# Two-layer transformer block on one NeuronCore: how the second layer's stacked q and k parts are cut into DMAs

## The chip, the cores and the metric

The kernel runs on one core of a Trainium2 chip. The metric is the device time of one execution in microseconds (us), lower is better; of several runs the median counts. The core's engines run side by side and meet only at semaphores: PE (TensorE, matrix products; PEld is its weight load), DVE (VectorE), ACT (ScalarE), POOL (GpSimd), and SP (SyncE), which here does nothing but wait and issue DMAs. "SPq" in a row is SP issuing one; the transfer itself runs later on the core's 16 DMA engines. A wait on SP holds back every DMA that stands behind it in SP's program.

## The reference

Two layers over x (2 batches of 512 tokens, 128 features, 16 heads of 8 features). The change touches the causal self-attention of the second layer only:

```
B, L, _ = x.shape
nx = _ln(x, ln1_scale, ln1_bias)
qkv = nx @ W_qkv
q, k, v = (_heads(qkv[..., i * D_MODEL:(i + 1) * D_MODEL], B, L) for i in range(3))
causal = jnp.tril(jnp.ones((L, L), jnp.bool_))[None, None]
ctx = _attend(q, k, v, causal)     # softmax(q k^T / sqrt(8)) v, per head
attn = jnp.transpose(ctx, (0, 2, 1, 3)).reshape(B, L, D_MODEL) @ W_self_out
x = x + attn
```

Ahead of it stands the whole first layer (quantised self-attention, cross-attention, gated feed-forward), and after it cross-attention and a feed-forward of the second layer.

## The kernel before, in words

**Parts and products.** q and k of the second layer are fp32. So that TensorE can form q k^T from bf16 operands, each is split into three bf16 parts, high, middle and low, whose sum is the fp32 value. The product of a head is then nine products of parts, each over the head's 8 features. The kernel puts the nine side by side on the contraction axis: `q_st` and `k_st` are tiles of 128 partitions by 2 x 16 x 512 columns (batch, head, token), and partitions 0 to 71 (`DATA` = 9 x 8) hold, for each of the nine products, the 8 feature rows of one part of q and of one part of k. One matmul over 72 partitions then gives a head's scores. Partitions 72 to 74 (`ROWS` = 75) hold three rows of ones in `k_st`, and in `q_st` the negated row maximum of each token, itself in three parts; with them one matmul of 75 partitions gives the scores already shifted.

**How the rows get there.** The projection leaves q^T with feature rows in the order head, feature. The stack needs, for each feature, all heads one after another in the free direction. SP therefore writes each part to a scratch tensor in HBM (`scr_q`, `scr_k`, 128 KB a part; `by_head` reorders the rows, 16 x 8 x 512 in the rows of order below) and reads it back as rows of 8192 bf16 values, that is 16 KB per partition. Per batch: three parts of q are written, and five slots of k (high, middle, low, high, middle again), then three DMAs of 24 partitions read all three parts of q into partitions 0, 24 and 48 (L359), and three more read slots u to u+2 of k into the same partitions (L365). Each of them moves 384 KB. For each batch all writes are issued first, in the order in which ACT and POOL make the parts (high: L711, middle: L716, low: L509), SP then waits until all writes of q have landed, issues the three reads of q, waits for the writes of k and for the end of the first layer's attention (`a_pv`), and issues the three reads of k. After both batches comes one DMA that broadcasts the ones into `k_st` (L370).

**Who waits for it.** Batch 1's stack is used first. While the DMAs run, PE and DVE find batch 0's row maxima from fp32 operands, without the stack (`max_unit`, PE L1148 and L1151, DVE L1650). Then DVE makes the three parts of the shift (L1703 to L1709), PE transposes them (`shift_T`, L1179), and only then PE waits for `s_stk` of q1 and k1 and runs `max_scores` for four heads of batch 1 (PE L1172 with the mask L1174, three filler matmuls L1225 after each head; DVE takes the maxima, L1692, of 16 tiles). Next PE waits for the last of these maxima, for q0 and k0, for the ones, and for batch 0's shift rows (`m_row`; ACT L729, SP L375 and L377), and enters the main loop over 32 heads (`scores_T` L1193, ACT exp L736 to L740, `pv1` L1208). Everything up to the output hangs on that loop.

SP's issue order is the order of the code; there is no planner. ACT issues eight tiny DMAs at the start and no others.

Of the kernel before, what the change touches and what calls it, by code (L numbers as in the profile page):

```python
# [24 lines left out]
BF16 = mybir.dt.bfloat16  # L25
# [5 lines left out]
P = 128  # L31
B, N, M = 2, 512, 77
H, DH = 16, 8
# [11 lines left out]
HV = 8  # L45
BIG = 1.0e30
PARTS = 3
DATA = PARTS * PARTS * DH
ROWS = DATA + PARTS

# [29 lines left out]
def build(nc, ins, out):  # L80
    ctx = ExitStack()
    with ctx:
# [3 lines left out]
        def sem(name):  # L86
            return ctx.enter_context(nc.semaphore(name))
# [16 lines left out]
        headmask4 = sb("headmask4", [P, G4])  # L104
        ones_k = sb("ones_k", [PARTS, N], BF16)
        ones_row = sb("ones_row", [1, P])
# [21 lines left out]
        q_st = sb("q_st", [P, B * H * N], BF16)  # L128
        k_st = sb("k_st", [P, B * H * N], BF16)
        k_z = k_st[:].rearrange("p (b t g n) -> p b t g n", b=B, t=G4, g=G4)  # L130
        q4 = q_st[:, 0:B * G4 * N].rearrange("p (b t n) -> p b t n", b=B, t=G4)
        kparts = q_st[:, B * G4 * N:B * (G4 + PARTS) * N].rearrange("p (b t n) -> p b t n", b=B, t=PARTS)
        zeros = sb("zeros", [P, N], BF16)
# [37 lines left out]

        qp, kp = ([t[:, (3 * w) * N // 2:(3 * w + 3) * N // 2].bitcast(BF16).rearrange("p (t n) -> p t n", t=PARTS)
                   for t in (share[:], arena[:, 0:3 * N])] for w in range(2))
# [15 lines left out]
        ps = ctx.enter_context(nc.psum_tensor("ps", [P, 8, N], F32))  # L189

        scr_i = nc.dram_tensor("scr_i", [B, 1 + PARTS, P, N], BF16, kind="Internal").ap()
        scr_q = nc.dram_tensor("scr_q", [B, PARTS, P, N], BF16, kind="Internal").ap()
        scr_k = nc.dram_tensor("scr_k", [B, 2 * PARTS - 1, P, N], BF16, kind="Internal").ap()
        scr_m = nc.dram_tensor("scr_m", [B, PARTS * H, N], BF16, kind="Internal").ap()


# [19 lines left out]
        a_scores, a_max, a_exp, a_rec, a_scaled, a_quant, a_T, a_evac, a_pv = (sem("a_" + n) for n in  # L216
            ["scores", "max", "exp", "rec", "scaled", "quant", "T", "evac", "pv"])
# [17 lines left out]
        s_hi, s_r, s_mid, s_lo, s_v, s_ones, y_q, s_raw, s_k1 = (sem("s_" + n) for n in  # L235
            ["hi", "r", "mid", "lo", "v", "ones", "yq", "raw", "k1"])
        k_ones = sem("k_ones")
        k_head4 = sem("k_head4")
        s_scr, k_scr = ([sem(n + str(b)) for b in range(B)] for n in ["s_scr", "k_scr"])
        s_stk = {n + str(b): sem("s_stk_" + n + str(b)) for n in "qk" for b in range(B)}  # L240

        m_scores, m_max, m_chain, m_parts, m_T, m_Ts, m_scr, m_row = (sem("m_" + n) for n in
# [36 lines left out]
        def _(sp):  # L279
# [62 lines left out]
            fill(1)  # L342
            place(1)

            def by_head(t):
                return t.rearrange("(d h) n -> h d n", d=DH)

            for b in range(B):
                for p, made in enumerate((s_hi, s_mid, s_lo)):
                    sp.wait_ge(made, 2 * b + 1)  # L350
                    sp.dma_start(by_head(scr_q[b, p]), qp[b][:, p, :]).then_inc(s_scr[b], 16)
                    sp.wait_ge(made, 2 * b + 2)
                    sp.dma_start(by_head(scr_k[b, p]), kp[b][:, p, :]).then_inc(k_scr[b], 16)
                    if p + PARTS < 2 * PARTS - 1:
                        sp.dma_start(by_head(scr_k[b, p + PARTS]), kp[b][:, p, :]).then_inc(k_scr[b], 16)
                sp.wait_ge(s_scr[b], 16 * PARTS)
                for u in range(PARTS):
                    at = PARTS * u * DH
                    sp.dma_start(q_st[at:at + PARTS * DH, b * H * N:(b + 1) * H * N],  # L359
                                 scr_q[b].rearrange("t (d h) n -> (t d) (h n)", d=DH)).then_inc(s_stk["q%d" % b], 16)  # L360
                sp.wait_ge(k_scr[b], 16 * (2 * PARTS - 1))
                sp.wait_ge(a_pv, 2 * B * H)
                for u in range(PARTS):
                    at = PARTS * u * DH
                    sp.dma_start(k_st[at:at + PARTS * DH, b * H * N:(b + 1) * H * N],  # L365
                                 scr_k[b, u:u + PARTS].rearrange("t (d h) n -> (t d) (h n)", d=DH))\
                        .then_inc(s_stk["k%d" % b], 16)

            sp.wait_ge(k_ones, 1)
            sp.dma_start(k_st[DATA:ROWS, :].rearrange("t (h n) -> t h n", n=N),  # L370
                         ones_k[:].unsqueeze(1).to_broadcast([PARTS, B * H, N])).then_inc(s_ones, 16)

            for b in range(B):
                sp.wait_ge(m_Ts, b + 1)
# [462 lines left out]
        def _(pe):  # L837
# [138 lines left out]
            for p in range(PARTS):  # L976
                t = mm(ps[:, 5, :], place_k[:, DH * (PARTS - p):DH * (PARTS - p) + P], kparts[0:32, 0, p, :],
                       start=(p == 0), stop=(p == PARTS - 1))
# [249 lines left out]
            for _ in range(FILL_WAIT):  # L1228
                mm(ps[:, 0, :], vi[:, 0:P], vi[:, feat(0)], start=True, stop=True)
            shift_T(0)  # L1230
            pe.wait_ge(s_stk["q1"], 16 * PARTS)
            pe.wait_ge(s_stk["k1"], 16 * PARTS)
            for i in range(H, H + AHEAD):
                max_scores(i, range(NB))
                keep_busy(FILL)
            pe.wait_ge(m_max, UNITS0 + NB * AHEAD)
            pe.wait_ge(s_stk["q0"], 16 * PARTS)
            pe.wait_ge(s_stk["k0"], 16 * PARTS)
            pe.wait_ge(s_ones, 16)
            pe.wait_ge(m_row, 16)  # L1240
            for i in range(B * H):
# [567 lines left out]
```

## Time and profile before

| | us |
|---|---|
| median of 3 runs | 458.72 (456.45 to 459.36) |
| the profiled execution, its own time | 456.91 |
| its span, first to last instruction | 455.2 |
| PE busy | 344.5 (76%) |
| DVE busy | 319.5 (70%) |
| ACT busy | 257.2 (57%) |
| POOL busy | 137.6 (30%) |
| queue q1 (nearly all of SP's DMAs) | 17.89 MB, 15.2% of 16 engines' span |

The shares are means over stages with different limits. The change lies in the stretch from about 254 to 307 us of the span. A DMA share of 0.75 means that 12 of the 16 DMA engines had a packet under way. DMA packets count in the stretch in which they start, so that a stretch of under a microsecond can show a share over 1 or too low.

### The profile page before, as it was taken

What the parts mean: (1) busy time and instruction counts of PE and PEld (TensorE: products, weight loads), DVE (VectorE), ACT (ScalarE), POOL (GpSimd) and SP (SyncE); (2) the same over time, 40 slices, a digit from 0 to 9 for tenths busy, and PEclk for the clock granted to TensorE, in tenths of its full rate; (3) what the DMA queues carried; (4) which work ended last, traced back from release to release, by engine and by line L of the source; (5) the groups of instructions that cost most, each with busy time, mean ns of one, the idle gap of its engine ahead of it and who ended that gap; (6) DMA issues with size and microseconds to landing.
All of it is one profiled execution on the core that took longest, in us unless ns stands there. A gap on an engine that the chain in (4) does not pass through costs nothing.

```text
span 455.2 us, 9181 instructions
## 1 busy us (share of the span) xinstructions
PE 344.5 (76%) x3265; PEld 215.6 (47%) x3265; DVE 319.5 (70%) x599; ACT 257.2 (57%) x571; POOL 137.6 (30%) x187
## 2 busy tenths in 40 slices
PE   3687777778867861546679777989989997789686
PEld 1244445545544550334536543445545554556564
DVE  4698998899999968989555637787760306756440
ACT  2386886697858822566643330015558783777542
POOL 4056666578765752323400530000000000000000
PEclk9798998798988865755799978999999999999999
DMA  7418431000000000000000377720000000000001
GB/s 200 127 51 273 139 96 24 0 2 1 2 0 1 2 1 0 0 1 1 0 2 1 88 181 177 134 40 0 1 2 10 1 2 0 1 1 1 1 1 46
DMA packets 16506, 18.41 MB, mean 40 GB/s; under 512 B 1404, under 2 KB 15918, under 8 KB 16174
## 3 DMA queue, kind: packets, MB, share of 16 engines
q1 hardware_dynamic: 16452, 17.89, 15.2%
q8 instruction: 26, 0.43, 0.4%
q14 instruction: 12, 0.10, 0.1%
q10 hardware_dynamic: 16, 0.00, 0.0%
HBM read 9.43 MB, written 3.77 MB: 29 GB/s over the span
## 4 chain that ended last, share of the span: by engine, by line
PE 42%; DVE 30%; issue 12%; ACT 9%; POOL 5%; DVEq 1%; ACTq 0%; POOLq 0%
DVE nmax L1479 7%; PE ps L1208 4%; PE ps L1193 4%; PE ps L1101 3%; ACT arena L592 3%; DVE nm L1650 3%; PE ps L849 3%; DVE share L1492 3%; DVE xmax L1570 3%; PE ps L1172 2%; PE ps L1148 2%; DVE xhat L1402 2%; PE ps L942 2%; PE ps L1288 2%; PE ps L1346 2%
## 5 line engine op out<-in xcount | busy, mean ns | idle before, releaser
L432 POOL TENSOR_SCALAR share<-arena,prec 128x512 f16<-128x512 f32 x128 | 90.5, 707 | 59.8 <-ACT prec L584 53.6
L592 ACT ACTIVATE arena<-ps,nmax 128x512 f32<-128x512 f32 x128 | 86.9, 684 | 34.0 <-DVE nmax L1479 33.6
L1479 DVE TENSOR_REDUCE nmax<-ps 128x2 f32<-128x1024 f32 x64 | 77.8, 1215 | 7.2 <-PE ps L942 6.8
L419 POOL TENSOR_TENSOR rstd<-vareps,neghalf 128x4 f32<-128x4 f32 x12 | 12.1, 1012 | 197.9 <-DVE vareps L1395 197.8
L942 PE MATMUL ps<-k_st,q_st 128*128 128x512 bf16 x128 | 50.6, 423 | 11.0 <-ACT arena L592 9.1
L955 PE MATMUL ps<-ident,share 128*128 128x128 f16 x512 | 44.3, 237 | 5.9 <-POOL share L432 4.9
L1492 DVE TENSOR_SCALAR share<-ps 128x1024 bf16<-128x1024 f16 x64 | 43.4, 678 | 2.6 <-PE ps L955 2.4
L955 PEld LDWEIGHTS ps<-ident,share 128*128 128x128 f16 x512 | 37.1, 107 | 16.8 <-issue 7.6
L967 PE MATMUL ps<-vi,share 128*128 128x8 bf16 x512 | 23.2, 169 | 17.5 <-DVE share L1492 16.5
L1692 DVE TENSOR_REDUCE nm<-ps 128x128 f32 (+1 forms) x64 | 28.4, 487 | 9.8 <-PE ps L1174 9.6
L736 ACT ACTIVATE arena<-ps 128x512 f32<-128x512 f32 x32 | 19.2, 600 | 24.6 <-PE ps L1195 24.3
L1650 DVE TENSOR_REDUCE nm<-ps 128x4 f32<-128x512 f32 (+3 forms) x16 | 23.5, 1490 | 12.3 <-PE ps L1151 12.2
L1570 DVE TENSOR_REDUCE xmax<-ps 128x16 f32<-128x1232 f32 x16 | 22.9, 1433 | 12.6 <-PE ps L1278 10.8
L967 PEld LDWEIGHTS ps<-vi,share 128*128 128x128 bf16 x512 | 19.1, 100 | 25.1 <-DVE share L1492 24.6
L1418 DVE TENSOR_TENSOR x<-ps,x 128x512 f32<-128x512 f32 x12 | 8.3, 690 | 31.5 <-PE ps L875 17.3
L1193 PE MATMUL ps<-q_st,k_st 75*128 75x512 bf16 (+3 forms) x128 | 30.1, 301 | 0.3 <-ACT arena L738 0.3
L942 PEld LDWEIGHTS ps<-k_st,q_st 128*128 128x128 bf16 x128 | 12.6, 102 | 30.5 <-ACT arena L592 24.4
L485 POOL TENSOR_TENSOR arena<-arena,xrec 128x1232 f32<-128x1232 f32 x8 | 17.9, 2248 | 27.9 <-DVE xrec L1584 27.9
L592 ACT ACTIVATION_READ_ACCUMULATOR arena<-ps,nmax 128x1 f32 x128 | 25.4, 198 | 0.0
L1004 PE MATMUL ps<-ident,x 128*77 128x128 f16 x128 | 13.6, 288 | 14.7 <-ACT x L648 14.7
L1195 PE MATMUL ps<-mask_kq,identb 128*128 128x128 bf16 x128 | 23.8, 219 | 0.0
L1575 DVE TENSOR_TENSOR arena<-ps,xmax 128x1232 f32<-128x1232 f32 x16 | 23.1, 1442 | 0.8 <-ACT arena L784 0.3
(205 smaller groups left out, 701.2 us busy)
## 6 DMA issues: line engine op xcount, KB each, us to landing
q_st<-scr_q SPq DMA_DIRECT2D x6, 384.0 KB
k_st<-scr_k SPq DMA_DIRECT2D x6, 384.0 KB
k_st<-zeros SPq DMA_DIRECT2D x1, 2048.0 KB, 10.6
k_st<-zeros SPq DMA_DIRECT2D x1, 1536.0 KB, 8.0
scr_i<-q_st SPq DMA_DIRECT2D x2, 384.0 KB, 2.6
scr_k<-share SPq DMA_DIRECT2D x5, 128.0 KB, 2.4
scr_k<-arena SPq DMA_DIRECT2D x5, 128.0 KB, 7.0
x<-in_x SPq DMA_DIRECT2D x2, 256.0 KB, 2.9
```

The lines of the kernel that those rows point to most:

```text
L432: w = pool.tensor_scalar(p16[:, r, j, q, :], pexp[:, r, j, q, :], prec[:, j, q:q + 1], H16, ALU.mult, ALU.add)
L592: nc.scalar.activation(pexp[:, r, j, q, :], ps[:, 2 * j + q, :], ACT.Exp, bias=nmax[:, j, q:q + 1], accum_out=psums[:, j, q:q + 1]).then_i ...
L942: mm(ps[:, 2 * j + q, :], q4[:, b, t, at:at + P], k_z[:, b, t, g, :], start=True, stop=True).then_inc(a_scores, 1)
L955: t = pe.transpose(bank16(4 + j)[:, at:at + P], p16[:, i % 2, j, q, k * P:(k + 1) * P], ident16[:])
L967: t = mm(ps[:, 6 + b, at:at + DH], pT[:, j, q, k, :], vi[:, w:w + DH], start=(k == 0), stop=(k == NB - 1))
L1193: mm(ps[:, bank, at:at + n], k_st[0:ROWS, i * N + k * P:i * N + (k + 1) * P], q_st[0:ROWS, i * N + k * P:(i + 1) * N], start=True, stop=False)
L1195: t = mm(ps[:, bank, at:at + P], identb[:], mask_kq[:], start=False, stop=True)
L1479: nc.vector.tensor_reduce(nmax[:, j, :], ps[:, 2 * j:2 * j + 2, :], AX.X, ALU.max, negate=True)\
L1492: ts(pT[:, j], bank16(4 + j), H16, 255.0, ALU.subtract, ALU.min).then_inc(a_evac, 1)
L1570: nc.vector.tensor_reduce(xmax[:].rearrange("p (k h) -> p k h", k=4), s_view, AX.X, ALU.max)\
L1650: nc.vector.tensor_reduce(nm0[:, q, g, :], ps[:, bank:bank + 4, 0:(q + 1) * P], AX.X, ALU.max, negate=True)\
L1692: nc.vector.tensor_reduce(nmflat[:, bass.ds(i + (NB - 1) * H * b + H * q, 1)], ps[:, q % banks, 0:(q + 1) * P], AX.X, ALU.max, negate=True)\
```

## The change

The nine products are put into another order on the partitions and read in other pieces. `q_st` now holds, by blocks of 16 partitions, (high, middle), (middle, low), (low, high), (high, middle), and in the last 8 partitions low; `k_st` holds (high, middle) three times, then (low, low), then low. These are the same nine pairs. Per batch five DMAs fill `q_st` and five `k_st`: four of 16 partitions (256 KB) and one of 8 (128 KB) each. The scratch has four slots each for q and k (q: high, middle, low, high; k: high, middle, low, low), so that eight writes of 128 KB per batch remain. The reads that need only high and middle parts (`q_early`, `k_early`) stand ahead of those that need a low part (`q_late`, `k_late`) in SP's program, but all ten reads stand behind all eight writes of the batch. The broadcast of the ones moves ahead of both batches, and with it a first wait for `a_pv`. PE waits for five landings in place of three on each `s_stk`.

```diff
@@ -45,6 +45,7 @@
 HV = 8
 BIG = 1.0e30
 PARTS = 3
+STACKS = 5
 DATA = PARTS * PARTS * DH
 ROWS = DATA + PARTS
 
@@ -189,8 +190,8 @@
         ps = ctx.enter_context(nc.psum_tensor("ps", [P, 8, N], F32))
 
         scr_i = nc.dram_tensor("scr_i", [B, 1 + PARTS, P, N], BF16, kind="Internal").ap()
-        scr_q = nc.dram_tensor("scr_q", [B, PARTS, P, N], BF16, kind="Internal").ap()
-        scr_k = nc.dram_tensor("scr_k", [B, 2 * PARTS - 1, P, N], BF16, kind="Internal").ap()
+        scr_q = nc.dram_tensor("scr_q", [B, PARTS + 1, P, N], BF16, kind="Internal").ap()
+        scr_k = nc.dram_tensor("scr_k", [B, PARTS + 1, P, N], BF16, kind="Internal").ap()
         scr_m = nc.dram_tensor("scr_m", [B, PARTS * H, N], BF16, kind="Internal").ap()
 
 
@@ -236,7 +237,8 @@
             ["hi", "r", "mid", "lo", "v", "ones", "yq", "raw", "k1"])
         k_ones = sem("k_ones")
         k_head4 = sem("k_head4")
-        s_scr, k_scr = ([sem(n + str(b)) for b in range(B)] for n in ["s_scr", "k_scr"])
+        q_early, q_late, k_early, k_late = ([sem(n + str(b)) for b in range(B)]
+                                            for n in ["q_early", "q_late", "k_early", "k_late"])
         s_stk = {n + str(b): sem("s_stk_" + n + str(b)) for n in "qk" for b in range(B)}
 
         m_scores, m_max, m_chain, m_parts, m_T, m_Ts, m_scr, m_row = (sem("m_" + n) for n in
@@ -342,33 +344,48 @@
             fill(1)
             place(1)
 
+            sp.wait_ge(k_ones, 1)
+            sp.wait_ge(a_pv, 2 * B * H)
+            sp.dma_start(k_st[DATA:ROWS, :].rearrange("t (h n) -> t h n", n=N),
+                         ones_k[:].unsqueeze(1).to_broadcast([PARTS, B * H, N])).then_inc(s_ones, 16)
+
             def by_head(t):
                 return t.rearrange("(d h) n -> h d n", d=DH)
 
+            def stack(dst, b, row, src):
+                sem_ = s_stk[("q" if dst is q_st else "k") + str(b)]
+                sp.dma_start(dst[row:row + src.shape[0] * DH, b * H * N:(b + 1) * H * N],
+                             src.rearrange("t (d h) n -> (t d) (h n)", d=DH)).then_inc(sem_, 16)
+
             for b in range(B):
-                for p, made in enumerate((s_hi, s_mid, s_lo)):
-                    sp.wait_ge(made, 2 * b + 1)
-                    sp.dma_start(by_head(scr_q[b, p]), qp[b][:, p, :]).then_inc(s_scr[b], 16)
-                    sp.wait_ge(made, 2 * b + 2)
-                    sp.dma_start(by_head(scr_k[b, p]), kp[b][:, p, :]).then_inc(k_scr[b], 16)
-                    if p + PARTS < 2 * PARTS - 1:
-                        sp.dma_start(by_head(scr_k[b, p + PARTS]), kp[b][:, p, :]).then_inc(k_scr[b], 16)
-                sp.wait_ge(s_scr[b], 16 * PARTS)
-                for u in range(PARTS):
-                    at = PARTS * u * DH
-                    sp.dma_start(q_st[at:at + PARTS * DH, b * H * N:(b + 1) * H * N],
-                                 scr_q[b].rearrange("t (d h) n -> (t d) (h n)", d=DH)).then_inc(s_stk["q%d" % b], 16)
-                sp.wait_ge(k_scr[b], 16 * (2 * PARTS - 1))
+                sp.wait_ge(s_hi, 2 * b + 1)
+                sp.dma_start(by_head(scr_q[b, 0]), qp[b][:, 0, :]).then_inc(q_early[b], 16)
+                sp.wait_ge(s_hi, 2 * b + 2)
+                sp.dma_start(by_head(scr_k[b, 0]), kp[b][:, 0, :]).then_inc(k_early[b], 16)
+                sp.wait_ge(s_mid, 2 * b + 1)
+                sp.dma_start(by_head(scr_q[b, 1]), qp[b][:, 1, :]).then_inc(q_early[b], 16)
+                sp.wait_ge(s_mid, 2 * b + 2)
+                sp.dma_start(by_head(scr_k[b, 1]), kp[b][:, 1, :]).then_inc(k_early[b], 16)
+                sp.dma_start(by_head(scr_q[b, 3]), qp[b][:, 0, :]).then_inc(q_late[b], 16)
+                sp.wait_ge(s_lo, 2 * b + 1)
+                sp.dma_start(by_head(scr_q[b, 2]), qp[b][:, 2, :]).then_inc(q_late[b], 16)
+                sp.wait_ge(s_lo, 2 * b + 2)
+                for at in (2, 3):
+                    sp.dma_start(by_head(scr_k[b, at]), kp[b][:, 2, :]).then_inc(k_late[b], 16)
+                sp.wait_ge(q_early[b], 32)
+                stack(q_st, b, 0, scr_q[b, 0:2])
+                stack(q_st, b, 48, scr_q[b, 0:2])
+                sp.wait_ge(k_early[b], 32)
                 sp.wait_ge(a_pv, 2 * B * H)
-                for u in range(PARTS):
-                    at = PARTS * u * DH
-                    sp.dma_start(k_st[at:at + PARTS * DH, b * H * N:(b + 1) * H * N],
-                                 scr_k[b, u:u + PARTS].rearrange("t (d h) n -> (t d) (h n)", d=DH))\
-                        .then_inc(s_stk["k%d" % b], 16)
-
-            sp.wait_ge(k_ones, 1)
-            sp.dma_start(k_st[DATA:ROWS, :].rearrange("t (h n) -> t h n", n=N),
-                         ones_k[:].unsqueeze(1).to_broadcast([PARTS, B * H, N])).then_inc(s_ones, 16)
+                for row in (0, 16, 32):
+                    stack(k_st, b, row, scr_k[b, 0:2])
+                sp.wait_ge(q_late[b], 32)
+                stack(q_st, b, 16, scr_q[b, 1:3])
+                stack(q_st, b, 32, scr_q[b, 2:4])
+                stack(q_st, b, 64, scr_q[b, 2:3])
+                sp.wait_ge(k_late[b], 32)
+                stack(k_st, b, 48, scr_k[b, 2:4])
+                stack(k_st, b, 64, scr_k[b, 2:3])
 
             for b in range(B):
                 sp.wait_ge(m_Ts, b + 1)
@@ -1228,14 +1245,14 @@
             for _ in range(FILL_WAIT):
                 mm(ps[:, 0, :], vi[:, 0:P], vi[:, feat(0)], start=True, stop=True)
             shift_T(0)
-            pe.wait_ge(s_stk["q1"], 16 * PARTS)
-            pe.wait_ge(s_stk["k1"], 16 * PARTS)
+            pe.wait_ge(s_stk["q1"], 16 * STACKS)
+            pe.wait_ge(s_stk["k1"], 16 * STACKS)
             for i in range(H, H + AHEAD):
                 max_scores(i, range(NB))
                 keep_busy(FILL)
             pe.wait_ge(m_max, UNITS0 + NB * AHEAD)
-            pe.wait_ge(s_stk["q0"], 16 * PARTS)
-            pe.wait_ge(s_stk["k0"], 16 * PARTS)
+            pe.wait_ge(s_stk["q0"], 16 * STACKS)
+            pe.wait_ge(s_stk["k0"], 16 * STACKS)
             pe.wait_ge(s_ones, 16)
             pe.wait_ge(m_row, 16)
             for i in range(B * H):
```

How SP's program reads around the change. The engine is SP; each row is a DMA with its destination, its source and its shape, and in brackets the semaphores for which SP waits ahead of it. `scr_q<-share` and `scr_q<-arena` are the writes of parts of batch 0 and of batch 1. The rows are of the kernel before, from the last writes of batch 0 to the ones:

```order
L351 DMA scr_q<-share 16x8x512 [waits s_lo]
L353 DMA scr_k<-share 16x8x512 [waits s_lo]
L359 DMA q_st<-scr_q 24x8192 [waits s_scr0]
L359 DMA q_st<-scr_q 24x8192 x2
L365 DMA k_st<-scr_k 24x8192 [waits a_pv,k_scr0]
L365 DMA k_st<-scr_k 24x8192 x2
...
L351 DMA scr_q<-arena 16x8x512 [waits s_lo]
L353 DMA scr_k<-arena 16x8x512 [waits s_lo]
L359 DMA q_st<-scr_q 24x8192 [waits s_scr1]
...
L370 DMA k_st<-ones_k 3x32x512 [waits k_ones]
```

The same engine and place in the changed kernel, batch 1 from its last writes on (batch 0 reads the same with 0 for 1 and `share` for `arena`):

```order
L371 DMA scr_q<-arena 16x8x512 [waits s_lo]
L374 DMA scr_k<-arena 16x8x512 [waits s_lo]
L374 DMA scr_k<-arena 16x8x512
L357 DMA q_st<-scr_q 16x8192 [waits q_early1]
L357 DMA q_st<-scr_q 16x8192
L357 DMA k_st<-scr_k 16x8192 [waits a_pv,k_early1]
L357 DMA k_st<-scr_k 16x8192 x2
L357 DMA q_st<-scr_q 16x8192 [waits q_late1]
L357 DMA q_st<-scr_q 16x8192
L357 DMA q_st<-scr_q 8x8192
L357 DMA k_st<-scr_k 16x8192 [waits k_late1]
L357 DMA k_st<-scr_k 8x8192
```

Six reads of 24 rows have become eight of 16 and two of 8; one write of the low parts that stood between others (the second k slot, L355) now stands last (L374).

Still on SP, the place of the ones in the changed kernel: behind the last reads of the first layer's attention and ahead of the first write of batch 0.

```order
L321 DMA k_st<-scr_i 8x4x512
L349 DMA k_st<-ones_k 3x32x512 [waits a_pv,k_ones]
L362 DMA scr_q<-share 16x8x512 [waits s_hi]
L364 DMA scr_k<-share 16x8x512 [waits s_hi]
```

The broadcast has moved from the end of the second layer's stack to its head; no instruction of PE, DVE, ACT or POOL has moved.

## Rows read from the trace of the kernel before

**Rows 1.** The page: TensorE clock (tenths), DMA share (tenths) and GB/s in 40 slices.

```profile
PEclk9798998798988865755799978999999999999999
DMA  7418431000000000000000377720000000000001
GB/s 200 127 51 273 139 96 24 0 2 1 2 0 1 2 1 0 0 1 1 0 2 1 88 181 177 134 40 0 1 2 10 1 2 0 1 1 1 1 1 46
```

**Rows 2.** Timeline around 300 us: start, us, what [idle before <-releaser].

```profile
299.23 0.40 PE L1179 MATMUL ps<-identb,nmp 128*48 128x128 bf16 x4 [1.21 <-DVE nmp L1709]
300.01 0.22 PE L1172 MATMUL ps<-k_st,q_st 72*128 72x128 bf16 x1 [0.38 <-issue]
300.43 6.47 DVE L1692 TENSOR_REDUCE nm<-ps 128x128 f32 x16 [1.26 <-PE ps L1174]
300.79 0.81 PE L1225 MATMUL ps<-qi,vi 128*128 128x512 bf16 x3
...
306.96 0.23 PE L1172 MATMUL ps<-k_st,q_st 72*128 72x128 bf16 x1 [0.50 <-DVE nm L1692]
```

**Rows 3.** Timeline of SP: the DMAs that it issues, start and us of issuing.

```profile
260.08 0.61 SPq L353 DMA_DIRECT2D scr_k<-share  x1
261.83 1.13 SPq L359 DMA_DIRECT2D q_st<-scr_q  x3
263.07 1.26 SPq L365 DMA_DIRECT2D k_st<-scr_k  x3
268.89 0.52 SPq L351 DMA_DIRECT2D scr_q<-arena  x1
...
273.83 0.60 SPq L353 DMA_DIRECT2D scr_k<-arena  x1
280.11 1.11 SPq L359 DMA_DIRECT2D q_st<-scr_q  x3
281.31 1.23 SPq L365 DMA_DIRECT2D k_st<-scr_k  x3
282.59 0.90 SPq L370 DMA_DIRECT2D k_st<-ones_k  x1
300.28 0.32 SPq L375 DMA_DIRECT2D scr_m<-nmT  x1
302.94 0.24 SPq L377 DMA_DIRECT2D q_st<-scr_m  x1
```

**Rows 4.** The DMA view: issues by line, count, size of each.

```profile
q_st<-scr_q SPq DMA_DIRECT2D x6, 384.0 KB
k_st<-scr_k SPq DMA_DIRECT2D x6, 384.0 KB
...
k_st<-zeros SPq DMA_DIRECT2D x1, 2048.0 KB, 10.6
...
q_st<-scr_i SPq DMA_DIRECT2D x12, 32.0 KB
k_st<-scr_i SPq DMA_DIRECT2D x12, 32.0 KB
```

**Rows 5.** Stretches: us, busy us of each engine, PEclk, DMA share, GB/s.

```profile
43.00:49.00 6.00, 4.58 (x57) 2.65 (x54) 4.78 (x8) 4.01 (x13) 3.63 (x6) 0.96 1.09 348
264.55:269.40 4.85, 4.85 (x20) 2.87 (x18) 0.00 (x0) 2.34 (x4) 0.37 (x1) 0.56 0.76 162
282.00:297.00 15.00, 14.02 (x121) 6.23 (x121) 12.64 (x9) 0.00 (x0) 0.00 (x0) 1.00 0.76 132
69.50:71.00 1.50, 0.84 (x17) 0.67 (x15) 1.50 (x4) 1.07 (x3) 1.18 (x2) 0.94 0.57 74
298.50:299.00 0.50, 0.00 (x0) 0.00 (x0) 0.43 (x3) 0.00 (x0) 0.00 (x0) 1.00 0.13 31
```

**Rows 6.** The same view: where the stack's traffic starts, pauses and ends.

```profile
262.00:262.50 0.50, 0.50 (x4) 0.45 (x3) 0.50 (x3) 0.00 (x0) 0.00 (x0) 0.50 0.02 6
262.50:263.00 0.50, 0.35 (x2) 0.00 (x0) 0.50 (x2) 0.11 (x1) 0.00 (x0) 0.50 1.14 393
277.00:281.00 4.00, 4.00 (x32) 1.56 (x27) 2.43 (x3) 0.00 (x0) 0.00 (x0) 0.75 0.56 189
297.00:298.50 1.50, 1.02 (x5) 0.29 (x3) 1.43 (x3) 0.00 (x0) 0.00 (x0) 1.00 0.33 69
```

**Rows 7.** The same view: the granted clock after a stretch with little PE work.

```profile
275.60:279.00 3.40, 3.40 (x26) 1.62 (x23) 1.23 (x3) 0.00 (x0) 0.00 (x0) 0.50 0.65 193
272.00:275.60 3.60, 1.12 (x20) 0.52 (x12) 2.70 (x2) 0.00 (x0) 1.52 (x2) 1.00 0.94 212
```

**Rows 8.** Timeline of PE: the same work at the half and at the full clock.

```profile
276.41 1.66 PE L1148 MATMUL ps<-arena 32*128 32x384 f32 x8
...
284.32 0.93 PE L1148 MATMUL ps<-arena 32*128 32x384 f32 x8 [0.19 <-DVE nm L1650]
```

**Rows 9.** Timeline of POOL: the ones are made.

```profile
166.71 0.30 POOL L451 MEMSET ones_k<- 3x256 f32 x1
```

## The prediction

> **What bounds the kernel now.** I read the page first, for the place of the stack's traffic: apart from the loads at the start, the DMA engines work only in the 23rd to 27th of 40 slices, about 250 to 307 us, and there at 0.7 and not at their full share [rows 1]. TensorE's clock is at its full level from the 26th slice on. Then the timeline around 300 us [rows 2]. PE transposes the shift from 299.23 to 299.63, as soon as DVE has made it, and then starts `max_scores` of batch 1 only at 300.01. The 0.38 us between are put down to "issue", which means that no engine is named; what stands there in the code is the wait for the landings of q1 and k1. So the two paths that meet here are nearly even: DVE's maxima and shift of batch 0 allow a start at 299.6, the DMAs one at 300.0. From there DVE takes 16 maxima in 6.47 us without a gap, and at 306.96 the main loop begins. What delays 300.0 delays the end of the kernel by as much, since everything behind it is a chain of PE, ACT and DVE. What brings q1 and k1 earlier gains at most 0.4 us, because DVE's path is next.
>
> Third, SP's timeline and the DMA view, for how the stack gets there [rows 3, 4]. Batch 0's last write is issued at 260.08, its reads from 261.83, and packets flow from the stretch 262.5 to 263.0 on [rows 6], about 1.0 us after the issue. Batch 1's writes are issued from 268.89 to 273.83, but they share the queue with batch 0's reads, and SP sees them landed only at 280.11. So the chain is: reads of batch 0, writes of batch 1, reads of batch 1, landing. It is a chain of DMA throughput, and the rate of the reads decides it.
>
> **What one read costs.** A read of 24 rows is 384 KB [rows 4], 393,216 bytes. In 264.55 to 269.40 hardly anything but batch 0's reads runs: 162 GB/s at a share of 0.76, that is 12 of 16 engines, two rows for each [rows 5]. One read takes 393,216 / 162,000 = 2.43 us. In batch 1 it is 132 GB/s at the same share, 2.98 us. Two readings of this rate are possible. (a) It belongs to the engines: 162 / 12 = 13.5 GB/s each. (b) It belongs to the partitions written: 162 / 24 = 6.8 GB/s each. The rows speak for (b). When the zeros are written over all 128 partitions, 16 engines move 348 GB/s, 21.8 each [rows 5], so an engine can do much more than 13.5. When the first layer's pieces of 8 partitions queue up, 74 GB/s flow at a share of 0.57, 9.3 per partition, and the ones, 3 partitions, reach 31 GB/s [rows 5]: the fewer partitions, the lower the total, whatever the engines could do.
>
> Under (b) the cost of a read of full 16 KB rows doesn't depend on how many rows it has: each partition takes its 16,384 bytes in 2.43 us, beside the others. Six reads per batch cost 14.6 us now; ten will cost 24.3 us, for the same bytes. Under (a) 16 rows go to 16 engines, one row each, half of what an engine does in a read of 24, so 1.21 us; ten take 12.1 us, which is shorter than now.
>
> The Trainium skill has a rule here (SBUF — State Buffer, "Door 1: The DMA port swizzle"): DMA bandwidth goes with how many of 16 ports the written partitions reach, four neighbouring partitions sharing one. By it, 24 rows reach six ports and 16 rows four, and at its figure of 27.2 GB/s a port I estimate 163 GB/s and 109 GB/s, or 2.4 us for either read. By that rule, the trace agrees with 162 GB/s; batch 1's 132 is below it. Its page DMA: Bandwidth & Descriptors ("Why a DMA increments its semaphore by 16 and not by 1") lets the row count choose the engines, 12 for 24 rows and 16 for 16, which by itself would favour the change; the sum by it alone is that of (a).
>
> **The sum, part by part.**
> - Writes: eight of 128 KB before and after, no byte changed. One of batch 0's moves to the end: the last write, issued at 260.08 for 0.61 us, gets a second behind it, so SP is free at 261.3. The early parts have landed by then, so the first read goes out about 0.5 us sooner than at 261.83, and packets flow from 262.3.
> - Reads of batch 0: 10 x 2.43 = 24.3, to 286.6. That is about 9 us later than now (262.8 + 14.6 = 277.4).
> - Batch 1's writes behind them, to its first read packet: now from 277.4 to 281.1, 3.7 us [rows 3, 6]. The early reads need only four of the eight writes, so part of the landing time is hidden behind the late ones; I take 3.2, to 289.8. This is all that "early" buys: no read runs ahead of a write in the queue.
> - Reads of batch 1: 24.3 at batch 0's rate, to 314.1. I take that rate for both, because the new reads alternate between distant blocks of partitions; batch 1's own 2.98 stays as a bound.
> - Landing: now 281.1 + 6 x 2.98 = 299.0, and PE starts at 300.0, so 1.0. q1 and k1 have landed at 315.1.
> - PE then starts `max_scores` 15.1 us later than at 300.01. SP's longer issuing (ten reads instead of six) lies under the transfers.
> - The clock. PE has nothing to do for 15 us. After 272.0 to 275.6, in which PE worked 1.12 of 3.60 us, the granted clock was 0.50 (1.2 GHz) from 275.6 to 279.0 [rows 7], and the same eight products took 1.66 us instead of 0.93 [rows 8]. The four heads of batch 1 cost DVE 1.62 us each and PE about 1.4 at the full level, by the 1.43 us from 300.01 to 301.44 (0.81 of it the fillers) [rows 2]. At half the clock PE needs some 2.8 and becomes the slower, 1.2 a head. With two heads or a little less in such a stretch: 2.0 us.
> - The ones: made at 166.71 [rows 9] and sent then, in a time without DMA traffic [rows 1]. They leave the tail of the stack, where they hold three engines until about 302 and the shift rows of batch 0 behind them (SP L375 to L377, 2.7 us apart [rows 3]). Worth nothing: DVE's maxima end at 306.9 and cover the shift rows. With PE waiting until 315 those rows are in long before.
> - Batch 0's stack, used 7 us after batch 1's, lands near 287.6: covered by 27 us.
>
> Sum: 456.9 (the profiled execution's own time) + 15.1 + 2.0 = 474.0. The median of the runs is 458.72, 1.8 above that execution; the runs spread over 2.9, so I leave 474.
>
> **Bounds.** Low rate: batch 0 at 2.43 and batch 1 at 2.98 gives a landing at 320.6, 20.6 late, 479.5 with the clock. High rate: 9.3 GB/s a partition, as in the reads of 8 partitions, is 1.77 us a read; landing at 262.3 + 17.7 + 3.2 + 17.7 + 1.0 = 301.9, 1.9 late, 459 to 460. The wait is gone altogether below (299.6 - 266.5) / 20 = 1.66 us a read. I stay with 2.43, since the reads of 24 rows have the same rows of 16 KB, the same tiles and the same source, while the pieces of 8 partitions move 4 KB a partition and each follows on other partitions.
>
> **Rivals.**
> 1. The engines set the rate, (a). Landing at 262.3 + 12.1 + 3.2 + 12.1 + 1.0 = 290.7, nine us before DVE's path is ready; the wait goes, 0.4 us are gained: 456.5 on the profiled execution, about 458 against the median. Not slower. For it: 16 engines instead of 12. Against it: 348 GB/s over 128 partitions. Chance 0.16. It decides for itself at 1.66 us a read.
> 2. Blocks overlap in part: an engine that is through with one block goes on to other partitions while its neighbours are not, as the pieces of 8 partitions seem to do. Reads of 1.7 to 2.2 us, landing at 301 to 310.5: 459 to 469. Chance 0.22.
> 3. Batch 1's reads are slow as they are now, or slower: 477 to 485. Chance 0.13.
> 4. Gain of over 1%: would need batch 0's maxima on DVE to move, which nothing here does. 0.01.
>
> **Numbers.** The forecast, a landing at 311 to 318 and 470 to 477, has 0.48. The low end of the range cuts off rival 1, the high end the last of rival 3: 460 to 481. A measurement of this kernel can tell about 1% from no change; within 1% (to 463.3) fall rival 1 and a part of rival 2, 0.22 together; faster 0.01, slower 0.77.
>
> **What would show it.** PE idle between L1179 and the first L1172, to about 315. Reads of 16 rows with all 16 engines busy (share near 1.0) at about 109 GB/s; under (a) 216 GB/s. Batch 1's first read issued near 288.7, not 280. Granted clock at 0.5 after L1172 starts. I am wrong if k1 lands by 299.6, and the size is wrong if a stretch of reads shows far from 109 GB/s.

## The result, and the profile after

| | before | after |
|---|---|---|
| median of 4 runs | 458.18 us (456.45 to 459.36) | 469.96 us (468.35 to 471.93) |
| the profiled execution | 456.91 | 468.35 |
| its span | 455.2 | 466.6 |

The changed kernel is slower: ratio 1.0262, 95% interval 1.0202 to 1.0323. The direction and the path were as forecast, and the size was a little smaller than the 474. (The median before is of four runs here; the 458.72 above is of three of them.)

The page after, the answer to [rows 1]:

```profile
PEclk9798998798979855756899789959999999999989
DMA  7319430000000000000000898910000000000001
GB/s 206 117 48 282 140 83 13 0 2 1 2 1 1 1 10 0 1 0 1 1 2 22 155 112 170 119 19 0 1 2 10 1 2 0 1 1 1 1 1 45
```

The DMA share in the stack's stretch is 0.8 to 0.9 where it was 0.7, yet taken together the slices move no more than before: more engines are busy at a lower rate each. The clock has one new slice near the half level, the 27th.

The timeline of the changed kernel around 300 us, the answer to [rows 2] (start, us, what, [idle before <-releaser]):

```profile
299.20 0.41 PE L1196 MATMUL ps<-identb,nmp 128*48 128x128 bf16 x4 [1.21 <-DVE nmp L1726]
308.11 0.27 PE L1189 MATMUL ps<-k_st,q_st 72*128 72x128 bf16 x1 [8.50 <-issue]
...
317.13 0.23 PE L1189 MATMUL ps<-k_st,q_st 72*128 72x128 bf16 x1 [0.50 <-DVE nm L1709]
```

DVE and PE are through with batch 0's shift at 299.6 as before; then PE stands for 8.50 us instead of 0.38. The code has only the wait for q1 and k1 there. From the first product to the main loop it takes 9.02 us instead of 6.95.

SP's timeline after, the answer to [rows 3]:

```profile
261.25 1.07 SPq L357 DMA_DIRECT2D q_st<-scr_q  x2
...
285.32 1.25 SPq L357 DMA_DIRECT2D q_st<-scr_q  x2
286.67 1.29 SPq L357 DMA_DIRECT2D k_st<-scr_k  x3
288.00 1.25 SPq L357 DMA_DIRECT2D q_st<-scr_q  x3
289.29 0.67 SPq L357 DMA_DIRECT2D k_st<-scr_k  x2
300.26 0.30 SPq L392 DMA_DIRECT2D scr_m<-nmT  x1
308.24 0.24 SPq L394 DMA_DIRECT2D q_st<-scr_m  x1
```

Batch 1's first read is issued 5.2 us later than at 280.11. The last two rows show something that the forecast overlooked: the 48 KB of shift rows go to HBM in a write issued at 300.26, and SP sees it landed only at 308.24, since it stands behind the reads in the queue. Before, that took 2.7 us.

Stretches of the changed kernel in which only reads of 16 rows run, batch 0 and batch 1, the answer to [rows 5], then the wait and the time after it (us, busy us of the engines, PEclk, DMA share, GB/s):

```profile
265.75:274.39 8.64, 5.75 (x35) 3.16 (x33) 2.76 (x2) 3.60 (x6) 4.49 (x4) 0.83 1.02 121
289.41:297.85 8.44, 7.83 (x64) 3.39 (x63) 7.25 (x5) 0.00 (x0) 0.00 (x0) 1.00 1.02 124
...
303.20:313.40 10.20, 5.07 (x22) 2.86 (x24) 3.88 (x8) 0.00 (x0) 0.00 (x0) 0.52 0.14 22
```

All 16 engines are busy (1.02), and they move 121 and 124 GB/s together where 12 moved 162 and 132. A read of 16 rows is 262,144 bytes: 2.17 and 2.11 us.

Each 16 KB row is one packet in the trace, with its own start and duration, so the forecast's sum can be held against it term by term. The packets of batch 0's reads run from 262.5 to 283.1, those of batch 1's from 286.3 to 306.5, and PE starts 1.6 us behind the last one.

**Where 11.4 us came from.** PE starts 8.1 us later (308.11 against 300.01). The halved clock adds 2.07 (9.02 against 6.95). That makes 10.2, and so late is the next landmark, the residual add at the end of the attention (359.78 before, 370.01 after). The rows are DVE's timeline, before and after:

```profile
359.78 0.69 DVE L1418 TENSOR_TENSOR x<-ps,x 128x512 f32<-128x512 f32 x1 [6.34 <-PE ps L875]
370.01 0.69 DVE L1435 TENSOR_TENSOR x<-ps,x 128x512 f32<-128x512 f32 x1 [6.34 <-PE ps L892]
...
436.75 0.69 DVE L1418 TENSOR_TENSOR x<-ps,x 128x512 f32<-128x512 f32 x1 [2.81 <-PE ps L875]
448.20 0.69 DVE L1435 TENSOR_TENSOR x<-ps,x 128x512 f32<-128x512 f32 x1 [4.03 <-PE ps L892]
```

Another 1.2 arise at the end of the kernel, where the clock is at about half again (0.54), which it was not in the profiled execution before:

```profile
443.20:446.50 3.30, 3.15 (x7) 1.86 (x8) 0.94 (x3) 0.91 (x3) 0.00 (x0) 0.54 0.00 0
```

456.9 + 8.1 + 2.1 + 1.2 = 468.3. The last term is not the change's: in the trace of experiment 4, which is the kernel before with only the ones moved, the clock has a longer such stretch at the same place of the program (0.57 from 431 to 439), and in that of experiment 8, a changed kernel, it has none (1.00 from 440 to the end).

```profile
431.00:439.00 8.00, 6.86 (x22) 4.33 (x22) 2.60 (x9) 3.00 (x5) 0.00 (x0) 0.57 0.00 0
```

So 10.2 us are explained by the change, and 1.2 vary from execution to execution.

### The profile page after: what moved, and what is told of

Read it like the earlier page. It is cut to its first block, busy times and chain, and to the rows that moved or that the text cites. A ratio compares the mean times of both kernels' runs of the same rounds, so it can differ in the third digit from the quotient of the medians.

```text
span 466.6 us, 9164 instructions
## 1 busy us (share of the span) xinstructions
PE 342.7 (73%) x3239; PEld 217.5 (47%) x3265; DVE 320.1 (69%) x599; ACT 257.3 (55%) x571; POOL 137.6 (29%) x187
## 4 chain that ended last, share of the span: by engine, by line
PE 37%; DVE 29%; issue 12%; ACT 8%; DMA 7%; POOL 4%; DVEq 1%; SPq 1%; ACTq 0%; POOLq 0%
DVE nmax L1496 8%; PE ps L1225 4%; PE ps L1210 3%; DMA q_st<-scr_q 3%; PE ps L1118 3%; DMA scr_q<-arena 3%; DVE share L1509 3%; PE ps L866 3%; DVE xmax L1587 2%; PE ps L1189 2%; ACT arena L609 2%; DVE xhat L1419 2%; PE ps L1363 2%; PE ps L1305 2%; PE ps L959 2%
## 5 line engine op out<-in xcount | busy, mean ns | idle before, releaser
L959 PE MATMUL ps<-k_st,q_st 128*128 128x512 bf16 x108 | 43.4, 424 | 15.4 <-ACT arena L609 13.5
L984 PE MATMUL ps<-vi,share 128*128 128x8 bf16 x512 | 23.2, 169 | 17.5 <-DVE share L1509 16.5
L1189 PE MATMUL ps<-k_st,q_st 72*128 72x128 bf16 (+1 forms) x64 | 17.9, 323 | 10.0 <-issue 8.5
```

Of the source, the lines that this page charges most:

```text
L959: mm(ps[:, 2 * j + q, :], q4[:, b, t, at:at + P], k_z[:, b, t, g, :], start=True, stop=True).then_inc(a_scores, 1)
L984: t = mm(ps[:, 6 + b, at:at + DH], pT[:, j, q, k, :], vi[:, w:w + DH], start=(k == 0), stop=(k == NB - 1))
L1189: mm(ps[:, bank, 0:n], q_st[0:DATA, i * N + q * P:i * N + n], k_st[0:DATA, i * N:i * N + n], start=True, stop=False)
```

## The experiments

All ratios are against runs of the kernel before on the same chip.

**1. The same reads on other partitions.** Each 16-row read goes to every fourth partition of the first 64, for q and k alike.

```diff
-                sp.dma_start(dst[row:row + src.shape[0] * DH, b * H * N:(b + 1) * H * N],
+                rows = slice(row, row + DH) if row == 64 else slice(row // 16, 64, 4)
+                sp.dma_start(dst[rows, b * H * N:(b + 1) * H * N],
```

> The changed kernel with the same ten reads per batch, the same rows, engines and order; only the partitions differ. Each read of 16 rows writes every fourth partition of the first 64 (block u takes u, u+4, ..., u+60) instead of 16 neighbours; the read of 8 rows stays on 64 to 71. q and k are permuted alike, so the products are the same. Theory 1 (neighbouring partitions share a path, and four engines on four neighbours wait for each other): a read of 16 rows takes 1.1 to 1.3 us instead of 2.16, a batch some 14 us instead of 20.5, batch 1's stack has landed by 295 and PE no longer waits after its shift transposes: 456 to 459 us. Theory 2 (each partition takes its 16 KB at a rate of its own, as the prediction worded it): nothing changes, 468 to 472. Theory 3 (a read has a fixed price whatever it writes): nothing changes either.

Measured: 457.98 us, ratio 0.9986 (0.9943 to 1.0028): the whole loss is gone. Its timeline of PE at the wait, and two stretches of reads:

```profile
300.08 0.40 PE L1197 MATMUL ps<-identb,nmp 128*48 128x128 bf16 x4 [1.20 <-DVE nmp L1727]
300.41 0.23 PE L1190 MATMUL ps<-k_st,q_st 72*128 72x128 bf16 x1
```

```profile
263.50:269.00 5.50, 5.46 (x20) 3.07 (x20) 0.37 (x1) 2.23 (x4) 0.24 (x1) 0.60 0.98 200
279.00:285.00 6.00, 5.85 (x44) 2.60 (x42) 4.44 (x3) 0.00 (x0) 0.00 (x0) 0.79 1.03 219
```

The same 16 engines move 200 to 219 GB/s, 1.2 to 1.3 us a read, and PE goes from the transposes straight on. So the number of reads, their order, the engines and the bytes are not by themselves what made the change slow. What did is that the 16 rows of one read are neighbours. This also rules out the prediction's wording of its reading (b): a partition has no fixed rate of its own.

**2. Only the cut.** The layout, bytes and order of before, every read of 24 rows split into 16 and 8 (and PE's counts doubled).

```diff
-                    sp.dma_start(q_st[at:at + PARTS * DH, b * H * N:(b + 1) * H * N],
-                                 scr_q[b].rearrange("t (d h) n -> (t d) (h n)", d=DH)).then_inc(s_stk["q%d" % b], 16)
+                    for t0, t1 in ((0, 2), (2, 3)):
+                        sp.dma_start(q_st[at + t0 * DH:at + t1 * DH, b * H * N:(b + 1) * H * N],
+                                     scr_q[b, t0:t1].rearrange("t (d h) n -> (t d) (h n)", d=DH))\
+                            .then_inc(s_stk["q%d" % b], 16)
```

> The kernel before with its own layout, bytes and order; each read of 24 rows is cut into one of 16 and one of 8 rows, so that twelve reads per batch take the place of six. Theories 1 to 3 of the run spread16: each of the twelve costs 2.0 to 2.2 us, 25 us per batch; batch 1's stack lands at 262.8 + 25 + 3.5 + 25 + 1.2 = 317 to 318, and the kernel takes 476 to 480 us. Rival (the engines set the rate, 13.5 GB/s each): 12 x 1.21 = 14.5 us, as before, 458 us.

Measured: 485.07 us, ratio 1.0618 (1.0525 to 1.0711). The direction is as expected, but it is 5 to 9 us slower than that. Its timeline of PE, and two stretches of the reads:

```profile
322.56 0.27 PE L1175 MATMUL ps<-k_st,q_st 72*128 72x128 bf16 x1 [23.18 <-issue]
```

```profile
266.00:274.00 8.00, 4.20 (x37) 2.67 (x39) 3.99 (x3) 3.01 (x5) 4.49 (x4) 0.93 0.94 66
298.00:306.00 8.00, 0.40 (x4) 0.24 (x4) 0.82 (x4) 1.87 (x2) 0.00 (x0) 0.68 0.92 66
```

At a share of 0.94 only 66 GB/s flow, and a packet of 16 KB takes up to 4.1 us there, where it took 1.1 to 1.3 in batch 0 of the kernel before. The reads of batch 0 last 28.2 us from first to last packet and those of batch 1 27.4, instead of the 25 that I had expected. An 8-row read occupies only half of the engines; that the alternation brings the halves out of step is my reading of it, not shown by this run. Experiment 6 looks at one such read ahead of others.

**3. PE kept busy during the wait.**

```diff
             shift_T(0)
+            for _ in range(34):
+                mm(ps[:, 0, :], vi[:, 0:P], vi[:, feat(0)], start=True, stop=True)
             pe.wait_ge(s_stk["q1"], 16 * STACKS)
```

> The changed kernel with 34 filler matmuls of 512 columns (about 7.3 us) on PE between its shift transposes and its wait for batch 1's stack; nothing waits for them. If the 9.0 us from the first product to the main loop (6.95 before) are the price of the halved clock after the idle time, the clock stays at its full level there, the stretch takes 7.0 us again and the kernel gets 2 us faster, 466 to 468 us against 470 in the median. If something else lengthened it, such as the late shift rows, it stays at 470.

Measured: 465.09 us, ratio 1.0154 (1.0073 to 1.0234), against 1.0262 without the fillers. The intervals overlap, and the median is 4.9 us lower where I had expected 2, so the trace has to decide what the clock is worth. Timeline and stretch:

```profile
298.42 7.51 PE L1249 MATMUL ps<-vi 128*128 128x512 bf16 x33
306.95 0.22 PE L1189 MATMUL ps<-k_st,q_st 72*128 72x128 bf16 x1 [1.02 <-issue]
```

```profile
307.00:314.00 7.00, 6.38 (x45) 3.34 (x47) 6.47 (x16) 0.00 (x0) 0.00 (x0) 1.00 0.03 7
```

The clock stays at 1.00, DVE takes the 16 maxima in 6.47 us without a gap, as in [rows 2], and the main loop starts 6.95 us after the first product. The 2.07 us are the price of the clock; the late shift rows have no part in them, since SP sent them on just as late here (at 307.09). The rest of the 4.9 us is not explained: in this execution PE started 1.16 us earlier (306.95 against 308.11), because the first read of the stack was issued earlier (259.43 against 261.25), which is ahead of the fillers and so not their doing.

**4. Only the ones early.** The kernel before, with the broadcast at the place that it has in the changed kernel.

```diff
             place(1)
+            sp.wait_ge(k_ones, 1)
+            sp.wait_ge(a_pv, 2 * B * H)
+            sp.dma_start(k_st[DATA:ROWS, :].rearrange("t (h n) -> t h n", n=N), ...).then_inc(s_ones, 16)
...
-            sp.wait_ge(k_ones, 1)
-            sp.dma_start(k_st[DATA:ROWS, :].rearrange("t (h n) -> t h n", n=N), ...).then_inc(s_ones, 16)
```

> The kernel before with one part of the change: the broadcast of the ones is moved ahead of both batches, behind the end of the first layer's attention. By the forecast's step it is worth nothing: the shift rows arrive 0.5 to 1 us sooner but DVE's maxima cover them, 457 to 459 us. A rival: it was the part that made room in the tail, worth up to 1 us.

Measured: 458.23 us, ratio 0.9991 (0.9944 to 1.0039), no difference. The shift rows do come sooner. SP's timeline, to be held against 300.28 and 302.94 in [rows 3]:

```profile
300.98 0.31 SPq L376 DMA_DIRECT2D scr_m<-nmT  x1
302.55 0.23 SPq L378 DMA_DIRECT2D q_st<-scr_m  x1
```

1.57 us apart instead of 2.66, and nobody waits for them.

**5. The rate of a read by its shape.** Extra reads of 16 KB rows in the idle time after the first layer's attention, four of each shape back to back.

```diff
             place(1)
+            sp.dma_start(scr_t, k_st[:, 0:8192]).then_inc(t_w, 16)
+            ...
+            for first, last, step in ((0, 24, 1), (0, 16, 1), (0, 64, 4), (0, 72, 3), (0, 32, 1), (0, 48, 1)):
+                rows = len(range(first, last, step))
+                for dst in (k_st[first:last:step, 0:8192], q_st[first:last:step, 0:8192],
+                            k_st[first:last:step, 8192:16384], q_st[first:last:step, 8192:16384]):
+                    sp.dma_start(dst, scr_t[0:rows, :]).then_inc(t_r, 16)
+                    done += 1
+                sp.wait_ge(t_r, 16 * done)
```

> The kernel before, with 24 extra reads in the time in which SP and the DMA engines are idle, after the first layer's attention: six shapes, four reads each issued back to back (into k_st, q_st and their second halves, all overwritten later), and SP waits for the four to land before the next shape. Rows are 16 KB. Shapes: 24 partitions from 0; 16 from 0; 16 as every fourth of 64; 24 as every third of 72; 32 from 0; 48 from 0. Theory 1 (a shared path for neighbouring partitions, four by four, with the partition 32 further on the same path): per read 2.4, 2.1 to 2.4, 1.1 to 1.3, 1.5 to 1.7, 2.1 to 2.4, and 4.2 to 4.8 us for 48, since 32 to 47 fall on the paths of 0 to 15. Theory 2 (each partition has its own rate): 2.2 to 2.4 us for every shape. Engine theory (13.5 GB/s an engine): 2.4, 1.2, 1.2, 2.4, 2.4, 3.6. The kernel's time stays at 456 to 460 us.

Stretches inside the six shapes: 16 rows from 0, 16 as every fourth, 48 from 0, 32 from 0, 24 as every third, and 24 from 0.

```profile
178.40:183.20 4.80, 3.48 (x41) 2.98 (x41) 4.25 (x5) 4.00 (x4) 2.25 (x1) 0.57 1.02 109
188.00:192.60 4.60, 1.11 (x21) 0.71 (x21) 3.35 (x4) 1.97 (x3) 2.25 (x1) 0.64 0.93 210
220.00:238.00 18.00, 13.97 (x84) 8.64 (x85) 8.91 (x25) 7.35 (x9) 1.01 (x1) 0.78 1.02 139
207.00:214.00 7.00, 4.39 (x52) 3.54 (x50) 6.93 (x9) 4.88 (x5) 3.30 (x2) 0.50 1.07 215
196.00:203.00 7.00, 3.32 (x46) 2.68 (x46) 6.34 (x9) 4.47 (x5) 3.69 (x2) 0.50 0.75 197
166.50:173.00 6.50, 2.07 (x12) 1.51 (x11) 5.15 (x13) 1.32 (x1) 1.02 (x1) 0.50 0.77 156
```

By bytes over rate, one read takes 2.41 us (16 rows), 1.25 (16 spread by four), 5.66 (48), 2.44 (32), 2.00 (24 spread by three) and 2.52 (24 from 0). The engine theory fails at the first: 16 engines are busy and move half of what they move when the rows are spread. The theory of a rate for each partition fails at the second and third: 16 rows in 1.25 us, and 48 rows need more than twice the time of 32. That last step fits the rows 32 to 47 falling on the paths of rows 0 to 15, which alone would double the 2.4 us to 4.8. Two numbers of theory 1 were off: 48 rows took 5.66 and not 4.2 to 4.8, and 24 spread by three 2.00 and not 1.5 to 1.7, because a read ends with its slowest engine and the load is uneven there (this reason is argued only). The kernel took 460.02 us in its one run.

**6. Order, step and the partition 32 further on.** Again extra reads in the idle time, in four groups.

```diff
+            cut24 = [(t, r, 24) for t in (k0, q0) for r in (0, 24, 48)]
+            for reads in (cut24, [(k1, 64, 8)] + cut24, [(t, r, 16) for t in (k0, q0) for r in (0, 16, 32, 48)],
+                          [(t, r, 16) for t in (k0, q0) for r in (0, 32)]):
+                for dst, row, n in reads:
+                    sp.dma_start(dst[row:row + n, :], scr_t[0:n, :]).then_inc(t_r, 16)
+                    done += 1
+                sp.wait_ge(t_r, 16 * done)
```

> The kernel before with 25 extra reads of 16 KB rows in the idle time after the first layer's attention, in four groups, each issued back to back and waited for. Group A: 24 rows at partitions 0, 24, 48, 0, 24, 48. Group B: one read of 8 rows at 64, then group A again, so that engines 0 to 7 are a read late against the others. Group C: 16 rows at 0, 16, 32, 48, twice. Group D: 16 rows at 0, 32, 0, 32. Theory 1 (four neighbouring partitions and the four 32 further on share one path, about 27 GB/s, and a read's engines keep in step if they start so): A 2.4 us a read, 14.6 us for six; B more than A plus one read of 2.1, as engines out of step meet on the same neighbours: 18 to 22 us; C 2.16 us a read, as in the changed kernel, 17.3 us for eight; D 2.4 us a read since 0 and 32 share, 9.6 us for four. Rival (the path is shared by four neighbours only): D as fast per read as C, 8.6 us or less. Rival for B (the slow batch 1 of the kernel before is due to its sources in HBM or to other traffic): B is A plus one read, 16.7 us.

SP's timeline, the issues at which each group starts (A, B, C, D; a group is waited for before the next):

```profile
164.59 1.13 SPq L359 DMA_DIRECT2D k_st<-scr_t  x3
...
181.07 1.41 SPq L359 DMA_DIRECT2D k_st<-scr_t  x4
...
203.19 1.69 SPq L359 DMA_DIRECT2D k_st<-scr_t  x4
...
222.28 0.77 SPq L359 DMA_DIRECT2D k_st<-scr_t  x2
```

The stretches inside D, C, A and B:

```profile
226.40:231.20 4.80, 4.80 (x29) 2.38 (x27) 1.95 (x3) 2.29 (x3) 0.00 (x0) 0.81 0.99 106
207.10:215.60 8.50, 5.76 (x69) 4.73 (x67) 8.40 (x10) 6.14 (x6) 3.81 (x2) 0.50 1.01 121
167.60:177.50 9.90, 2.52 (x16) 1.62 (x15) 8.51 (x20) 2.64 (x2) 1.35 (x2) 0.50 0.75 157
184.00:199.00 15.00, 6.65 (x93) 4.67 (x93) 13.58 (x14) 8.32 (x8) 3.63 (x2) 0.72 0.75 133
```

- A takes 16.5 us with its landing, B 22.1: one more read of 8 rows costs 5.6 us and lowers the rate of the reads of 24 from 157 to 133 GB/s at the same share. These are the two rates of [rows 5], 162 in batch 0 and 132 in batch 1. The packets of the traces show what differs; engines are in step when the packets of a read take equal times. In A a packet takes 1.13 to 1.30 us, in B 1.13 to 2.11; in the kernel before it is 1.12 to 1.29 in batch 0 and 1.15 to 1.84 in batch 1, in the stretches of [rows 5]. The sources, the tiles and the quiet around them were the same in A and B, so engines out of step are enough for the slow rate, and batch 1 of the kernel before shows the same mark. What brought it out of step there (the writes ahead of its reads are a candidate) wasn't tried.
- C, 16 rows going on to the next 16 each time, runs at 121 GB/s, 2.17 us a read, as in batch 0 of the changed kernel. The 16 rows from 0 in experiment 5, always on the same partitions, took 2.41, and D, alternating between 0 and 32, 2.47. Going on to other neighbours saves 0.24 us a read; going 32 on saves nothing.

**7. The kernel before with spread reads.** The ones early, and read u on every third partition of 72.

```diff
-                    at = PARTS * u * DH
-                    sp.dma_start(q_st[at:at + PARTS * DH, b * H * N:(b + 1) * H * N],
+                    sp.dma_start(q_st[u:DATA:PARTS, b * H * N:(b + 1) * H * N],
```

> The kernel before with the ones early, its six reads of 24 rows per batch kept, but read u goes to every third partition of 72 (u, u+3, ..., u+69) instead of 24 neighbours. Theory 1: a read takes 1.5 to 1.7 us instead of 2.4 to 3.0, a batch 9 to 10 us, and batch 1's stack lands by 288 instead of 299.9. PE then starts its maxima of batch 1 right behind the shift transposes, 0.4 us earlier than before: 0.999 of the time before, the most that can be had here. Theory 2: reads stay at 2.4 us.

Measured: 456.47 us, ratio 0.9986 (0.9948 to 1.0025): not to be told from the kernel before. Timeline of PE and a stretch of batch 1's reads:

```profile
297.30 0.40 PE L1178 MATMUL ps<-identb,nmp 128*48 128x128 bf16 x4 [1.20 <-DVE nmp L1708]
297.63 0.23 PE L1171 MATMUL ps<-k_st,q_st 72*128 72x128 bf16 x1
```

```profile
278.00:286.00 8.00, 7.55 (x72) 3.42 (x69) 6.94 (x6) 0.00 (x0) 0.00 (x0) 1.00 0.78 203
```

The reads flow at 203 GB/s, 1.9 us each instead of 2.98, the wait is gone, and what is gained is the 0.4 us that stood there. The reads were again slower than the 1.5 to 1.7 us that I expected.

**8. Reads only behind all writes.** The changed kernel, with the early part of its order undone.

```diff
                 sp.wait_ge(q_early[b], 32)
+                sp.wait_ge(q_late[b], 32)
+                sp.wait_ge(k_early[b], 32)
+                sp.wait_ge(k_late[b], 32)
```

> The changed kernel with one part undone: SP waits for all eight writes of a batch before the first of the ten reads, so no read goes ahead of a late write's landing. By the forecast the early order buys 0.5 us per batch in the pause between writes and reads (3.3 us after, 3.7 before): batch 1's stack lands 0.5 to 1.5 us later than at 308.1, 470 to 472 us. If the early order carries more than that, 474 or more.

Measured: 472.15 us, ratio 1.033 (1.0277 to 1.0383), just above the 470 to 472 expected. The interval overlaps that of the changed kernel (1.0202 to 1.0323), so again the trace decides. Its timeline of PE:

```profile
312.44 0.26 PE L1192 MATMUL ps<-k_st,q_st 72*128 72x128 bf16 x1 [12.05 <-issue]
```

PE stands 12.05 us instead of 8.50, so the early order is worth about 3.55 us between these two executions, about 1.8 per batch, more than the landing 0.5 to 1.5 later that I gave it. The part of the change that was meant to save time does save some; the cut costs more than the early order gives.

## Why the prediction was right, and where it missed

- **What bounds, and who waits.** Right. DVE's path ends at 299.6 as before, and the whole delay of the attention (10.2 us) is the wait for q1 and k1 plus the clock.
- **The price of a read, 2.43 us: too high.** It was 2.17 and 2.11 us for 16 rows, and about 2.0 for 8. The term was taken from reads of 24 rows; experiment 5 shows 2.41 for 16 rows sent to the same partitions again and again, and experiment 6 shows the 0.24 us that a change of neighbours gives back. This is the whole of the 7.0 us by which the landing (315.1 forecast, 308.1 measured) came earlier: ten reads took 20.6 us in batch 0 and 20.2 in batch 1, where the sum has 24.3 for each, which makes 7.8 less; the first packet came 0.2 later than the 262.3 of the sum, and PE started 1.6 us behind the last packet where the sum has 1.0.
- **The right number, in part by luck.** A landing at 308.1 and a read at 2.1 to 2.2 us are not the forecast's own, 311 to 318 and 2.43. They are those of its second rival, "blocks overlap in part" (1.7 to 2.2 us a read, landing at 301 to 310.5), which had 0.22. The landing missed by 7.0 us and the median by only 4.0 (474 against 469.96), because two things that have nothing to do with the reads lie on top: the 1.2 us at the end, and the 1.6 us between the profiled execution (468.35) and the median.
- **Reading (b), a rate that belongs to the partitions: wrong as worded.** It gave the right side, since it ruled out the engines, but by experiments 1 and 5 the rate belongs to groups of neighbours. That is the rule of the Trainium skill weighed in the prediction (SBUF — State Buffer, "Door 1: The DMA port swizzle"): four neighbours and the four 32 further on share a port. The traces agree, with 109 GB/s for four groups, 215 for eight, 106 when a read of 0 to 15 is followed by one of 32 to 47. Where the two readings differ, in spread rows and in 48 rows, the rule was right in kind and my wording wrong, though 48 rows took longer (5.66 us) than the doubling to 4.8. That the groups are four wide is the page's figure: the shapes run here would come out the same with groups of eight. The sentence that a read costs the same however many rows it has holds from 16 to 32 rows only (2.4 to 2.5 us; 5.66 for 48).
- **Batch 1 at batch 0's rate: right**, 124 against 121 GB/s, though the kernel before had 132 against 162. The reason given, alternation between distant blocks, was not tested, so that this term came out right without its reason being shown. What the traces show is that the reads of 16 rows stay in step in both batches: a packet takes 2.15 to 2.16 us in the stretch of batch 0 and 2.09 to 2.11 in that of batch 1, whereas the reads of 24 rows fell out of step (experiment 6, B). Why 16 rows keep in step is open.
- **The pause between batches: right.** From batch 0's last read packet (283.1) to batch 1's first (286.3) it is 3.2 us, as in the sum. Batch 1's first read was issued at 285.32 and not near 288.7, because batch 0's reads were shorter. My estimate of 0.5 for the early order compared with the kernel before; against a kernel that waits for all writes it is 1.8 per batch.
- **The clock, +2.0: right**, 2.07 measured, and experiment 3 takes it away.
- **The ones, worth nothing: right** (experiment 4). But "long before" was wrong for the shift rows. They don't depend on when PE gets its data, but on the queue: they stood 8.0 us behind the stack's reads, and SP could send them on only at 308.24. They were hidden all the same, since the main loop starts at 317.13.
- **Not foreseen:** 1.2 us from a low stretch of the clock near the end (443.2 to 446.5). It is not the change's: such a stretch stands in some of the traces of either kernel's variants and not in others, as shown behind the result. What brings it is open.

## What to carry to other kernels

Look at which partitions a DMA writes, not only at how many engines it takes: 16 long rows on 16 neighbouring partitions kept every engine busy at 109 to 124 GB/s, and the same rows on every fourth partition ran at 200 to 219. If the order of rows is free, as on a contraction axis where both operands can be permuted alike, spread each read over the partitions before cutting it into more pieces. And before speeding up a transfer, ask what ends next: here 0.4 us was all there was to gain, and 26 us to lose (experiment 2).

## What the runs showed of the hardware that I had not expected

- One extra read of 8 rows ahead of six reads of 24 cost 5.6 us, more than two reads' time: the packets of the reads behind it no longer take equal times (1.13 to 2.11 us instead of 1.13 to 1.30), and the loss goes on through most of them (157 to 133 GB/s). That they meet on the same partitions is my explanation of it. With alternating 16 and 8 rows it fell to 66 GB/s at a DMA share of 0.94.
- A small write behind long reads in the same queue waited for them: 8.0 us from issue to SP seeing it landed, where 1.6 us is the time in an empty queue (experiment 4).
- The share of busy DMA engines is no measure of their work: 0.75 went with 162 GB/s, 1.02 with 121.
